# Decayed graph sum with layer norm: the lead of the masks over the carries follows the place in a slab

### What is the reference?

```python
support = x @ weight                                   # x 8192x64, weight 64x64
mask = (adj != 0)                                      # adj 8192x8192 f32
rank = cumsum(mask, axis=1); deg = rank[:, -1:]
k = minimum(deg, 100)
pos = rank - (deg - k)
w = mask * where(pos > 0, 0.5 ** (k - pos), 0)
out = layernorm(x + w @ support + bias)
```

### What does the change do?

The number of pairs whose masks are made ahead of the carries was 4 up to pair 100 of 128 and then fell to 3, 2 and 1 (at pairs 108 and 116). Now it goes by the place n in the slab. In the first slab: 4, from the 6th place 3, from the 14th 2, from the 24th 1. In the other three: 1 at place 0, 2 at place 1, 3 from place 3, 2 from place 12, 1 from place 22. The operations and their sizes stay the same; only their order on VectorE changes, and with it the moments at which ring buffers come free.

```diff
-    AHEAD = ((0, 4), (100, 3), (108, 2), (116, 1))
+    AHEAD_FIRST = ((0, 4), (6, 3), (14, 2), (24, 1))
+    AHEAD = ((0, 1), (1, 2), (3, 3), (12, 2), (22, 1))
...
         def compared_by(i):
-            j = min(STEPS, i + [ahead for first, ahead in AHEAD if i >= first][-1]) - 1
+            slab, n = divmod(i, PAIRS)
+            j = min(STEPS, i + [ahead for first, ahead in (AHEAD if slab else AHEAD_FIRST) if n >= first][-1]) - 1
             return max(masks_made.index((j, c)) for c in CS) + 1
```

### What did one profiled run look like?

The page is one execution under the profiler, slowest core; times in us unless marked ns, Lnnn a source line. Parts: engine busy times, 40 slices in busy tenths (PEclk is TensorE's granted clock), DMA queues, the critical chain, the costliest instruction groups (busy, mean ns, idle before and its releaser), DMA issues.

```text
span 696.4 us, 8576 instructions
## 1 busy us (share of the span) xinstructions
PE 609.4 (88%) x2794; PEld 262.7 (38%) x2794; DVE 570.5 (82%) x849; ACT 530.5 (76%) x529; POOL 149.5 (21%) x198
## 2 busy tenths in 40 slices
PE   3797579789899998789888999978888999999995
PEld 3342224233335433333334443323333544444443
DVE  3997997787889898677888899767888788988983
ACT  0876469678786887678787798858778689999993
POOL 5011232112111232111111133211111133212121
PEclk9999999999999999999999999999999999999998
DMA  8999999999999999999999999999999989999960
GB/s 320 432 425 426 427 425 373 407 426 423 426 426 425 428 422 426 364 427 427 422 428 420 398 404 426 372 404 428 424 426 424 373 336 404 392 375 418 419 267 32
DMA packets 26268, 275.86 MB, mean 396 GB/s; under 512 B 7024, under 2 KB 7024, under 8 KB 8432
## 3 DMA queue, kind: packets, MB, share of 16 engines
q1 hardware_dynamic: 21408, 273.18, 95.1%
q0 software_dynamic: 4576, 2.11, 1.1%
q10 hardware_dynamic: 240, 0.02, 0.0%
HBM read 272.66 MB, written 2.10 MB: 395 GB/s over the span
## 4 chain that ended last, share of the span: by engine, by line
DMA 39%; PE 35%; DVE 19%; issue 5%; ACT 1%; DVEq 1%; POOLq 0%; POOL 0%; SPq 0%
DMA adj_ring<-in_adj_blocks 37%; PE acc L745 14%; PE count L717 13%; DVE mask L494 7%; PE count L713 6%; DVE mask L512 6%; DVE mask L492 4%; DMA x_cols<-in_x_columns 1%; PE acc L759 1%; PE count L795 1%; DVE sums L595 1%; DVE support L579 1%; ACT wts L449 1%; DVEq L491 0%; DVE y L603 0%
## 5 line engine op out<-in xcount | busy, mean ns | idle before, releaser
L449 ACT ACTIVATE wts<-count,shift 128x1024 uint16<-128x1024 f32 x256 | 281.3, 1114 | 128.0 <-PE count L717 128.0
L745 PE MATMUL acc<-wts,support 128*128 128x512 bf16 x1024 | 300.7, 380 | 0.8 <-DVE y L603 0.6
L447 ACT ACTIVATE wts<-count 128x1024 uint16<-128x1024 f32 x256 | 248.7, 1021 | 8.2 <-PE count L717 7.7
L492 DVE TENSOR_SCALAR mask<-adj_ring,absent 128x1024 bf16<-128x1024 f32 x256 | 192.6, 752 | 75.6 <-DMA adj_ring<-in_adj_blocks 60.8
L413 POOL DMA_DIRECT2D rows<-mask x128 | 112.4, 878 | 525.5 <-DVE mask L512 510.8
L717 PE MATMUL count<-mask,count_all 128*128 128x512 bf16 x512 | 154.2, 383 | 58.8 <-DVE mask L512 58.8
L512 DVE TENSOR_TENSOR mask<-mask,wts 32x1024 bf16<-32x1024 bf16 x248 | 166.4, 687 | 25.9 <-ACT wts L449 20.2
L494 DVE TENSOR_SCALAR mask<-adj_ring 128x1024 bf16<-128x1024 f32 x256 | 184.3, 720 | 0.0
L713 PE MATMUL count<-mask,count_lo 128*128 128x512 bf16 x512 | 153.3, 381 | 3.5 <-ACT wts L447 2.0
L717 PE MATMUL count<-mask,count_hi 128*128 128x512 bf16 x512 | 153.7, 382 | 1.8 <-ACT wts L449 1.8
L745 PEld LDWEIGHTS acc<-wts,support 128*128 128x128 f16 x1024 | 100.1, 98 | 124.1 <-issue 5.1
(11 more groups left out here) (85 smaller groups left out, 96.6 us busy)
## 6 DMA issues: line engine op xcount, KB each, us to landing
adj_ring<-in_adj_blocks SPq DMA_DIRECT2D x118, 2048.0 KB, 15.8
adj_ring<-in_adj_blocks SPq DMA_DIRECT2D x20, 1024.0 KB, 14.8
x_cols<-in_x_columns SPq DMA_DIRECT2D x1, 2048.0 KB, 8.8
rows<-mask POOLq DMA_DIRECT2D x128, 4.0 KB, 5.9
sums<-in_adj_blocks SPq DMA_DIRECT2D x32, 64.0 KB, 12.1
out<-y POOLq DMA_DIRECT2D x6, 256.0 KB, 9.1
out<-y SPq DMA_DIRECT2D x2, 256.0 KB, 2.0
bias_sb<-in_bias ACTq DMA_DIRECT2D x2, 0.2 KB, 5.4
```

What stands on the lines that cost most here:

```text
L447: act.activation(bits, count[c][:, :], ACT.Relu, scale=float(FIELD)).then_inc(wts_ready[c], 1)
L449: act.activation(bits, count[c][:, :], ACT.Relu, bias=shift[:, 0:1], scale=float(FIELD))\
L492: dve.tensor_scalar(mask[j][:, HI, c, :], ring[:, first + HI, :], 0.0, absent[:, 0:1], ALU.not_equal, ALU.add)
L745: mm(halves_of(acc[c])[h], support[:, place_of(n), b, :, :].rearrange("p d s -> p (d s)"), wts[c][e % WTS][:, h * BANK:(h + 1) * BANK], st ...
```

### How fast was the old version?

| | before |
|---|---|
| time, median of 3 runs | 698.85 us (698.29 to 702.14) |
| profiled execution, its own time | 698.2 us |
| its span | 696.4 us |
| TensorE (PE) busy | 609.4 us, 88% |
| VectorE (DVE) busy | 570.5 us, 82% |
| ScalarE (ACT) busy | 530.5 us, 76% |
| DMA moved | 275.86 MB, mean 396 GB/s |
| chain that ended last | DMA 39%, PE 35%, DVE 19%, issue 5% |

### Faster or slower?

Run time stayed within half a per cent, up by 0.36%.

With the change the kernel takes 701.16 us (median, 699.12 to 703.06), against 698.45 us before on the same chips: ratio 1.0036, 95% interval [1.0024, 1.0047]. The profiled execution took 700.17 us, its span 698.4 us. The change made the kernel slower by 0.36%; 690 us had been forecast.

What follows compares the result with a forecast made beforehand. The prediction took TensorE to bound the end: 696 - 13 = 683 us of span. Then the loads bind instead, 664 + 24 = 688, with 1 us added for ring buffers held longer; it forecast 690 us, range 684 to 698.

Steps and rivals of the forecast that it cites:

- TensorE enters the last slab three pairs, 13 us, further on: At the last slab's start: TensorE, trailing by only one pair, enters up to three pairs further on, 3 x 4.3 = 13 us.
- That is 13 us less work before the end: In the last slab, where TensorE is saturated: 13 us less work, taking the span from 696 to 683 us.
- the growth of the lead to three pairs: After each slab boundary: a cost to be paid again in every slab from slack of 0.6 us a pair, 20 us a slab.
- the extra work at a slab's start: At each boundary: two TensorE turns of 1.9 us and the left-over counts, some 5 us, to be paid from slack.
- The loads bind instead, end near 664 us, and the end follows 24 us later: 688 us: Last slab: loads, ending near 672 us before, recover 5 us and a few others; 664 + 24 = 688 us.
- The strongest way to the other side: Late landings reach TensorE at once, falls at pairs 12 and 22 stall loads some 4 us: about 702 us; slower 0.09.

### Why was the prediction wrong?

The prediction summed up a head start of 13 us, loads that end 8 us sooner and an end of the span 24 us behind them. Measured were 701.16 us against 698.45, ratio 1.0036. Two things made that: the head start did not turn into time, since the loads had got no further (the bytes moved show that; that the loads alone keep the gain this small is argued), and the place at which the lead falls in the last slab took another 0.5% (shown by a run that moved this number alone).

- **TensorE enters the last slab three pairs, 13 us, further on.** Right: the carries of pair 95 end at 512.0 us instead of 528.9, 16.9 us sooner.

- **That is 13 us less work before the end.** This step failed. The lead was in computing only; up to 525 us the DMA had moved the same bytes in both kernels (mean 414 GB/s in both). The changed kernel computes close behind its loads, and it met them: 16.9 us ahead at pair 95, it was 6.4 us ahead at pair 107 and 0.7 us behind at pair 117. On the way TensorE paused for 4.96, 2.06, 3.14 and 2.04 us, 12.2 us in all, each time for a carry that stood in VectorE's program behind masks of a later pair, with VectorE waiting for their load (2.57, 1.56, 3.95 and 2.27 us). The prediction named the growth of the lead to three pairs and the extra work at a slab's start and put both at nothing, to be paid from slack. Over the second and third slab that held (15.4, 16.1 and 16.9 us ahead at the end of the first three). In the last slab the growth can take some 9.8 us by an estimate (two pairs' loads of 4.9 us). Without it the kernel was 9.1 us ahead at pair 107 instead of 6.4, not 16.9: then the loads fell behind during the extra work, to 352 GB/s.

- **The loads bind instead, end near 664 us, and the end follows 24 us later: 688 us.** Both terms were mis-sized. The full rate of the loads ended near 668 us (672 before): they moved 405 GB/s from 525 to 632 us, against 385 before, still below the 424 to 427 of the steady stretches. And the end of the span came 30 us behind them, not 24 (counted from the last load's landing, 26 us and not 22). At its last long wait, until 632.1 us, the changed kernel had still to do pairs 118 to 127, ten pairs at 4.4 us each (the pitch of the carries from pair 119 to 124 in the traces before and after), plus a tail of some 19 us from the last carry: 635 + 44 + 19 = 698 us, the span. From there to the last carry TensorE's trace has no pause of over 0.5 us, so there was nothing in which a late start could be made good.

- **The strongest way to the other side**, late landings that reach TensorE at once and loads that stall some 4 us at the falls of the lead in each of three slabs, was priced at about 702 us and given a chance of 0.09. Its first half is what happened. Its second did not: in the 15 us behind the two falls of the second slab the loads ran at 422 and 423 GB/s, of the third at 409 and 400, which is 1 us or less each against 427 (1.5 us at the first fall of the last slab, 384 GB/s), and up to 525 us both kernels had moved the same bytes. That 702 came so near to 701.16 is in part luck.

- **The main cause of the slowdown** is the place at which the lead falls from two pairs to one in the last slab. With the fall at place 22, a carry of pair 116 and then those of pair 117 wait behind masks of pair 118 for loads that they do not need, until 626.4 and 632.1 us. With that one number put to 20, everything else of the change kept, the kernel took 697.47 us, ratio to before 0.9985 [0.9970, 1.0000], against 1.0036 [1.0024, 1.0047]; the 2.04 us pause was gone and TensorE was busy for the whole of 630 to 645 us. With the last slab's leads of before the ratio was 0.9977 [0.9959, 0.9996], again with the fall at 20. The Trainium skill, PSUM — Partial Sum Buffer, section "Engine vs sequencer instructions", says that VectorE's queue is strict FIFO; the trace agrees: VectorE stood still for 3.95 us until 619.63, waiting for a load, while the weights that the next carry needs had been there since 616.9 us.

- **The clock** is a follower at the late pauses. In the changed kernel it was at half speed for 3.4 us behind each of the pauses at 618.6 and 632.2 us. With the pauses filled by repeated matmuls it stayed full from 615 to 645 us, and the ratio was 1.0036 [1.0020, 1.0052], the same; the carries of pair 119 ended 0.9 us sooner. The Trainium skill, TensorE: Matmul & The Clock Gate, section "HAM oscillation — how this bites in real kernels", warns that waits for DMA drop TensorE to the lower clock; the rows agree (0.89 of full clock in 615:630 and in 630:645), but here most of that time would have been spent waiting for the same loads. The 6.8 us at half clock at the last slab's start, which before did not have, were not tested; they are at most 3.4 us of work (estimate), and some 44 us later TensorE paused for 2.06 us all the same, so part of that would have been lost in any case.

- **What the rest of the gain came to.** With the lead constant at one in the last slab the growth pause went, but the ring was held and the loads fell to 352 and 379 GB/s between 540 and 570 us: 697.02 us, ratio 0.9977. With the fall at place 18 the ratio was 0.9989. With loads of half the size for the last 16 pairs and the change's leads it was 1.0003, and with the left-over rows of the last slab asked for 12 places sooner 1.0019. The best of these is 0.23% under before, where 1.2% had been forecast. That the loads of the last slab set this floor is what the traces suggest; no run made those loads themselves faster, so it is argued, not shown.

### What carries over to other kernels?

A head start in computing is worth nothing behind a stream of loads unless the loads get further too: compare the bytes moved up to the point, not only where the busy engine stands. Where one in-order engine both makes data ahead and releases the next step, every item ahead is a wait put in front of the release; look at which load each step stands behind, late in the kernel above all, where nothing is left in which to recover. Such schedules are tuned at single places: moving one fall of the lead by two places of 32 moved the time by 0.5%, more than the whole change did.

### What did the runs show of the hardware?

- TensorE's granted clock went to 0.50 around or just behind single pauses of 4.96, 3.14 and 2.04 us, between stretches in which it was mostly busy. Ahead of the tail the trace before shows two such spells, 6.8 us in all, the trace after nine of 3.4 or 6.8 us, 37.5 us in all; the mean clock of the core went from 0.992 to 0.969. It did not follow every pause: none came behind the one of 2.06 us at 576.8 us in that trace. These three spells, as windows of the trace after:

```profile
525.90:532.70 6.80, 4.71 (x12) 1.64 (x13) 6.11 (x8) 1.34 (x2) 0.94 (x1) 0.50 1.00 424
621.40:624.80 3.40, 3.04 (x8) 1.11 (x9) 2.96 (x5) 1.11 (x1) 0.94 (x1) 0.51 0.98 419
635.10:638.50 3.40, 3.40 (x9) 1.22 (x8) 1.28 (x2) 2.15 (x3) 0.52 (x1) 0.50 1.02 424
```

- A full DMA share is not full throughput. In 610:615 of after, while the left-over rows (4 KB each, landing from 613.5 to 621.7 us) are read beside the large loads, the share was 1.06 at 317 GB/s; in 555:570 it was 1.01 at 431. Asked for 12 places sooner, the rows took the dip with them: 1.08 at 331 GB/s in 550:555. Where loads start late because their ring buffer is still held, the share falls with the rate: 0.78 at 292 GB/s in 555:570 of before, 0.89 at 352 in 540:555 with the lead held at one.
